# Two more sets of transposes sent through memory, in 1 KB runs, in a two-layer macaron block

## The chip, the cores and the metric

One core of a Trainium2 chip runs the whole kernel in one launch. The metric is the device time of that launch in microseconds (us). The runs come in one state (granted TensorE clock 1.0), so medians are compared directly.

## The reference

The input `x` is 2 batches of 512 rows of 256 numbers, f32. Three residual steps follow each other:

```
x = x + 0.5 * ffn(layernorm(x))          # first feed-forward
x = x + attention(layernorm(x))          # its own residual and a second layernorm lie inside
x = x + 0.5 * ffn(layernorm(x))          # second feed-forward, the same weights
ffn(h)       = fwht(silu(h W1^T) * (h W3^T)) W2^T        # hidden size 1024
attention(y) = y + concat(local, softmax(q k^T * scale + mask) value) project^T
local, value = halves of linear * gelu(pre_gelu);  q, k are 32 wide, the mask is causal with a slope
```

## The kernel before, in words

**Tiles and precision.** A batch `b` is 4 tiles (`NT`) of 128 rows. Products keep f32 accuracy by splitting each operand in a high part (a rounded copy, made by ScalarE) and a low part (operand minus high part, made by VectorE), and by running three matmuls in place of one (`three`, L1072 being the matmul of the helper `mm`). So nearly every tensor that TensorE reads passes ScalarE once and VectorE once.

**Steps.** `steps()` (L71 to L107) is a list written by hand. TensorE, ScalarE and VectorE each walk the same list in order, each doing its own part of a step, and wait for each other by semaphores. A step is (kind, layer, batch, index): `t` turns a normalized tile of rows into columns, `up` is a chunk of 128 hidden units (two times 6 matmuls of 512 columns, one pair of banks of the 4-bank PSUM `ring`), `had` the Hadamard mixing of weights, `down` the second matrix, `qk`, `loc` and `val` the products with `expand`, `score` the logits, `pt` the transposed exponentials, `vw` the value tile times its part of `project`, `out` the rest of the attention product. The kinds other than up, loc and val write to the 4-bank PSUM `acc`; the n-th such step takes bank n % 4, so it waits until the step four before it has been read out (`occupants`, `released_by`).

**The gate.** For up, loc and val, ScalarE applies Silu or Gelu (L625), VectorE multiplies (`gate`, L870, which frees the ring banks), ScalarE makes the high part (`gate_high`, L632) and VectorE the low part (`gate_low`, L876). High and low parts are held back until a later step; `HELD_THROUGH` and `deferred` say past which steps they may be held.

**Transposes.** Most tiles are turned by TensorE (`transposes`, L1112: two 128x128 transposes a tile into a bank of `acc`). Three groups, listed in `SHUFFLED`, go another way: the exponentials of both batches (`pt`, layer 0) and the last normalization, `t` of layer 2, batch 1. For these the SyncE queue (SP) issues `shuffle(group)` (L463 to L475): 16 DMAs that place the 32x32 blocks of each tile at their transposed places in `staged_blocks`, in runs of 128 B. VectorE then turns every 32x32 block in one instruction (`turn`, L969) at the point of the list that `TURNED_AFTER` names, and the high and low parts (L676 and L904 for a normalized tile, L709 and L1003 for a tile of exponentials) are made from that. A `t` tile of the first feed-forward of batch 1 (layer 0, batch 1) and of the second of batch 0 (layer 2, batch 0) is turned by TensorE.

**Order around the change.** First feed-forward: t(0,0), up(0,0) 0 to 5, t(0,1) tiles 0 and 1, up 6, t(0,1) tiles 2 and 3, up 7, then up(0,1). `ffn_normalize(0, 1)` writes the four normalized tiles of batch 1 after up(0,0,3) on VectorE; it waits for GpSimd's reciprocal roots (L513). Attention of batch 1: `qk`, loc(1,0), the four pt and four vw of batch 0 in turn, out 0 and 1, score 0 and 1 of batch 1, out 2, score 2 and 3, out 3, `ffn_normalize(1, 0)`, val(1,0), val(1,1), loc(1,1), t(2,0) tiles 0 to 2, vw(1,0), t(2,0) tile 3, vw(1,1). Second feed-forward: up(1,0,0), vw(1,2), vw(1,3), the pt of batch 1, up(1,0,1), the out steps of batch 1, and on.

**Queue of SP.** In order: all loads, the wait for the Hadamard pieces and the load of expand and project (L460, L461), then for each batch the copy of half the q and k rows (L483), with the shuffle of batch 0's exponentials ahead of batch 1's copy, the other two shuffles, and the stores (L490).

Of the kernel before, what the change touches and what calls it, by code (L numbers as in the profile page):

```python
# [69 lines left out]
def steps():  # L70
# [21 lines left out]
    def attention():  # L92
# [5 lines left out]
                + loc[0] + t[1] + val[0] + [("qk", 0, 1, 0)] + loc[1][:1] + alternate(pt[0], vw[0])  # L98
                + out[:2] + score[1][:2] + out[2:3] + score[1][2:] + out[3:] + val[1] + loc[1][1:] + t[0][:3]
                + vw[1][:1] + t[0][3:] + vw[1][1:2])  # L100

    def second_ffn():
        up, t, down = [tiles("up", 1, b, NC) for b in range(B)], tiles("t", 2, 1), tiles("down", 1, 0)
        return (up[0][:1] + tiles("vw", 0, 1)[2:] + tiles("pt", 0, 1) + up[0][1:2] + tiles("out", 0, 1) + up[0][2:]
                + down[:2] + t + down[2:] + up[1] + tiles("down", 1, 1))
# [11 lines left out]
                    ("score", 0, 1, 1): (("out", 0, 0, 0), ("out", 0, 0, 1)), ("score", 0, 1, 3): (("out", 0, 0, 2),)}  # L117
TURNED_AFTER = {("qk", 0, 1, 0): ("pt", 0, 0), ("up", 1, 0, 0): ("pt", 0, 1), ("down", 1, 0, 0): ("t", 2, 1)}
# [9 lines left out]
HELD_THROUGH = alternate(tiles("pt", 0, 0), tiles("vw", 0, 0, NT - 1)) + tiles("t", 2, 0, NT - 1) + tiles("vw", 0, 1, 1)  # L128
# [7 lines left out]
SHUFFLED = [("pt", 0, 0), ("pt", 0, 1), ("t", 2, 1)]  # L136
BLOCK = 32
BLOCKS = P // BLOCK

# [75 lines left out]
def build_macaron(nc, x_d, w13_d, w2_d, expand_d, proj_d, const_d, gb_d, pos_d, out_d):  # L215
    with ExitStack() as ctx:
# [28 lines left out]
        with nc.sbuf_tensor("staged_blocks", [P, sum(range(1, NT + 1)), P], F32) as staged:  # L245
            pass

        QKS = sb("qk_rows", [P, 2, S], F32R)
        sb("staged_rest", [P, sum(range(1, NT + 1)) * P - 2 * S])
# [51 lines left out]
        warm_done = sem("warm_done")  # L301
        blocks_moved = [sem(f"blocks_moved{n}") for n in range(len(SHUFFLED))]
        turned = sem("turned")
        pos_abs, pos_exp, pos_ln, pos_slope = sem("pos_abs"), sem("pos_exp"), sem("pos_ln"), sem("pos_slope")

        def logits(b, i):

            at = P * (b * sum(range(1, NT + 1)) + sum(range(1, i + 1)))
            return raw[:, at:at + (i + 1) * P]
# [40 lines left out]
        def shuffle_tiles(group):  # L350

            if group[0] == "pt":
                m = P * sum(range(1, NT + 1))
                return raw[:, group[2] * m:(group[2] + 1) * m].rearrange("p (m q) -> p m q", q=P)
            return normed[:, :, :].rearrange("p t (k q) -> p (t k) q", q=P)

        def transposed_probs(s):

            source = logits(*s[2:]) if shuffled(s) else acc_bank(s)[:, 0:(s[3] + 1) * P]
            return source.rearrange("p (j q) -> p j q", q=P)  # L360

        def filled(s):

            if shuffled(s):
                return turned, SHUFFLED.index(s[:3]) + 1
# [68 lines left out]
        def _(sp):  # L434
# [22 lines left out]

            for n in range(NC * D // SPLIT):
# [3 lines left out]
            def shuffle(group):  # L462

                n, tiles_in = SHUFFLED.index(group), shuffle_tiles(group)
                if group[0] == "pt":
                    sp.wait_ge(exp_ready, SOFT[(*group, NT - 1)] + 1)
                else:
                    sp.wait_ge(normed_ready, NORMED[(*group, NT - 1)] + 1)
                if n:
                    sp.wait_ge(turned, n)  # L470
                for i in range(BLOCKS):
                    for j in range(BLOCKS):
                        r, c = slice(i * BLOCK, (i + 1) * BLOCK), slice(j * BLOCK, (j + 1) * BLOCK)
                        sp.dma_start(staged[c, 0:tiles_in.shape[1], r], tiles_in[r, :, c])\
                            .then_inc(blocks_moved[n], 16)  # L475

# [7 lines left out]
            for group in SHUFFLED[1:]:  # L484
                shuffle(group)
# [102 lines left out]
        def _(act):  # L588
# [57 lines left out]
            def exponentials(b):  # L646
                for i in range(NT):
                    n = NT * b + i
                    act.wait_ge(logits_ready, n + 1)
                    row = logits(b, i)  # L650
# [649 lines left out]
```

## Time and profile before

| | us |
|---|---|
| median of 3 runs | 199.2 (199.13 to 199.37) |
| the profiled execution's own time | 199.04 |
| span of its instructions | 197.3 |
| TensorE matmul busy | 190.1 (96%) |
| VectorE busy | 135.8 (69%) |
| ScalarE busy | 95.9 (49%) |
| GpSimd busy | 51.5 (26%) |

Busy time is the union of an engine's instructions. A timeline row gives its start in us from the span's start, its length, the engine, the line, what it writes and reads, the count, and in brackets the idle time before it with what ended it. Merged rows overlap slightly, since the end of a matmul is modelled: the cost of a piece is best read as the distance between two starts.

### The profile page before, as it was taken

What the parts mean: (1) busy time and instruction counts of PE and PEld (TensorE: products, weight loads), DVE (VectorE), ACT (ScalarE), POOL (GpSimd) and SP (SyncE); (2) the same over time, 40 slices, a digit from 0 to 9 for tenths busy, and PEclk for the clock granted to TensorE, in tenths of its full rate; (3) what the DMA queues carried; (4) which work ended last, traced back from release to release, by engine and by line L of the source; (5) the groups of instructions that cost most, each with busy time, mean ns of one, the idle gap of its engine ahead of it and who ended that gap; (6) DMA issues with size and microseconds to landing.
All of it is one profiled execution on the core that took longest, in us unless ns stands there. A gap on an engine that the chain in (4) does not pass through costs nothing.

```text
span 197.3 us, 2966 instructions
## 1 busy us (share of the span) xinstructions
PE 190.1 (96%) x1005; PEld 160.7 (81%) x1005; DVE 135.8 (69%) x309; ACT 95.9 (49%) x189; POOL 51.5 (26%) x58
## 2 busy tenths in 40 slices
PE   7899999999999999999989999999999999999994
PEld 2598888888888888888878877998888888888894
DVE  2848777997869967688999765988646642455522
ACT  3367454959516763666793656611443203443200
POOL 3269696000369920199200200002000000000000
DMA  5990000063000020133200232000131110000011
GB/s 160 359 317 33 0 0 2 0 219 132 0 0 0 3 53 0 17 62 61 54 0 0 41 62 35 0 3 2 27 53 28 35 48 27 0 0 3 0 53 53
DMA packets 19935, 9.57 MB, mean 49 GB/s; under 512 B 15952, under 2 KB 18384, under 8 KB 19664
## 3 DMA queue, kind: packets, MB, share of 16 engines
q1 hardware_dynamic: 19472, 8.99, 16.6%
q10 hardware_dynamic: 448, 0.39, 0.6%
q8 instruction: 8, 0.13, 0.3%
q14 instruction: 7, 0.06, 0.1%
HBM read 5.97 MB, written 1.05 MB: 36 GB/s over the span
## 4 chain that ended last, share of the span: by engine, by line
PE 91%; DVE 5%; DMA 1%; ACT 1%; issue 1%; DVEq 0%
PE ring L1072 56%; PE acc L1072 33%; DMA residual<-x_in 1%; PE acc L1112 1%; DVE qk_rows L913 1%; DVE bn L789 1%; DVE hidden_T L876 1%; DVE w_prod_split L1007 1%; PE acc L1120 1%; ACT w_prod_split L714 0%; DVE probs_T L1003 0%; DVE gated L870 0%; ACT qk_rows L637 0%; DVE residual L953 0%; DVE mean_var L792 0%
## 5 line engine op out<-in xcount | busy, mean ns | idle before, releaser
L1072 PE MATMUL ring<-normed_T,w_split 128*128 128x512 f32 (+1 forms) x408 | 89.9, 378 | 0.6 <-DVE normed_T L904 0.3
L1072 PEld LDWEIGHTS ring<-normed_T,w_split 128*128 128x128 f32 x408 | 72.8, 188 | 14.8 <-issue 1.2
L625 ACT ACTIVATE gated<-ring 128x512 f32<-128x512 f32 x40 | 23.8, 597 | 50.7 <-PE ring L1072 49.2
L1072 PE MATMUL acc<-w_split,hidden_T 128*128 128x512 f32 (+1 forms) x247 | 45.3, 333 | 0.0
L1072 PEld LDWEIGHTS acc<-w_split,hidden_T 128*128 128x128 f32 x247 | 38.4, 189 | 5.6 <-DVE w_split L997 0.4
L870 DVE TENSOR_TENSOR gated<-gated,ring 128x512 f32<-128x512 f32 x34 | 23.3, 686 | 27.8 <-PE ring L1072 27.6
L876 DVE TENSOR_TENSOR hidden_T<-gated,hidden_T 128x512 fp32r<-128x512 f32 x32 | 22.9, 717 | 1.5 <-ACT hidden_T L632 1.1
L632 ACT ACTIVATE hidden_T<-gated 128x512 fp32r<-128x512 f32 x32 | 20.1, 628 | 5.7 <-DVE gated L870 5.6
L1072 PE MATMUL ring<-normed_T,expand_split 128*128 128x512 f32 x96 | 22.6, 391 | 0.0
L1072 PEld LDWEIGHTS ring<-normed_T,expand_split 128*128 128x128 f32 x96 | 17.8, 188 | 3.7
L947 DVE TENSOR_TENSOR residual<-residual,acc 128x256 f32<-128x256 f32 x24 | 9.9, 412 | 12.8 <-PE acc L1072 12.7
L513 POOL TENSOR_TENSOR rstd<-var_eps,minus_half 128x4 f32<-128x4 f32 x5 | 5.2, 1050 | 40.9 <-DVE var_eps L833 40.8
L1072 PE MATMUL acc<-proj_split,hidden_T 128*128 128x256 f32 x96 | 13.8, 286 | 1.5 <-DVE residual L953 1.1
L1072 PEld LDWEIGHTS acc<-proj_split,hidden_T 128*128 128x128 f32 x96 | 12.6, 191 | 2.3 <-DVE residual L953 1.3
L529 POOL TENSOR_SCALAR outer_norm<-residual,mean_var,rstd 128x256 f32<-128x256 f32 x8 | 12.1, 1514 | 0.2
L1072 PE MATMUL acc<-w_prod_split,probs_T 128*128 128x256 f32 x60 | 8.5, 283 | 0.0
L651 ACT ACTIVATE raw<-raw,soft_stats 128x128 f32<-128x128 f32 (+3 forms) x8 | 4.5, 558 | 7.8 <-DVE soft_stats L926 7.8
L541 POOL TENSOR_TENSOR w_split<-raw,w_split 128x512 fp32r<-128x512 f32 x5 | 6.5, 1299 | 6.6 <-ACT w_split L601 5.0
L956 DVE TENSOR_TENSOR residual<-residual,acc 128x256 f32<-128x256 f32 x16 | 6.7, 420 | 2.1 <-PE acc L1072 1.6
L676 ACT ACTIVATE normed_T<-acc 128x256 fp32r<-128x256 f32 x16 | 5.9, 382 | 4.1 <-PE acc L1112 2.0
L1072 PEld LDWEIGHTS acc<-w_prod_split,probs_T 128*128 128x128 f32 x60 | 7.8, 192 | 0.0
L575 POOL TENSOR_SCALAR position_bias<-position_bias,pos 128x512 f32<-128x512 f32 x1 | 2.4, 2394 | 19.7 <-DVE pos L858 19.7
(93 smaller groups left out, 196.9 us busy)
## 6 DMA issues: line engine op xcount, KB each, us to landing
raw<-w_in SPq DMA_DIRECT2D x7, 256.0 KB, 3.4
staged_blocks<-raw SPq DMA_DIRECT2D x32, 40.0 KB, 2.0
w_raw<-expand_in SPq DMA_DIRECT2D x1, 1152.0 KB, 5.0
w_raw<-w_in SPq DMA_DIRECT2D x1, 1024.0 KB, 6.5
out<-residual SPq DMA_DIRECT2D x8, 128.0 KB, 1.7
residual<-x_in SPq DMA_DIRECT2D x6, 128.0 KB, 6.1
w_raw<-proj_in SPq DMA_DIRECT2D x1, 512.0 KB, 6.3
normed<-normed SPq DMA_DIRECT2D x4, 128.0 KB, 2.2
```

The costliest lines, as they stand in the source:

```text
L513: nc.gpsimd.tensor_tensor(rstd[:, c], ve[:, c], minus_half[:], ALU.pow).then_inc(rstd_ready, 1)
L529: nc.gpsimd.tensor_scalar(outer[:, t % 2], X[:, b, t], mv[:, c, 0:1], rstd[:, c:c + 1], ALU.subtract, ALU.mult).then_inc(outer_ready, 1)
L541: nc.gpsimd.tensor_tensor(W13[:, c, 1], w13_raw[:, c % 4], W13[:, c, 0].bitcast(F32), ALU.subtract).then_inc(pool_w13_lo, 1)
L625: nc.scalar.activation(gated[:, n % GATE_BUFS], ring_bank(s), ACT.Silu if s[0] == "up" else ACT.Gelu).then_inc(act_ready, 1)
L632: nc.scalar.activation(gate_dst(s, 0), product_tile(s), ACT.Copy).then_inc(gate_hi, 1)
L651: nc.scalar.activation(row, row, ACT.Exp, scale=-1.0, bias=soft[:, n, 0:1], accum_out=soft[:, n, 1:2]).then_inc(exp_ready, 1)
L676: nc.scalar.activation(XT[:, b, 0, :, i * P:(i + 1) * P], src.rearrange("p (k m) -> p k m", k=KD), ACT.Copy).then_inc(xt_hi, 1)
L870: nc.vector.tensor_tensor(product_tile(s), gated[:, n % GATE_BUFS], ring_bank(s, 1), ALU.mult)\
L876: nc.vector.tensor_tensor(gate_dst(s, 1), product_tile(s), gate_dst(s, 0).bitcast(F32), ALU.subtract)\
L947: nc.vector.tensor_tensor(X[:, b, t], X[:, b, t], half, ALU.add).then_inc(x_half, 1)
L956: nc.vector.tensor_tensor(X[:, b, t], X[:, b, t], acc_bank(s)[:, 0:D], ALU.add).then_inc(x_done, 1)
L1072: return nc.tensor.matmul(out, stationary, moving, start=start, stop=stop)
```

## The change

It adds two groups to `SHUFFLED`: t(0,1) and t(2,0), so that TensorE turns neither. All five groups now go another way: 4 DMAs write the source area (32 rows each, in runs of 1 KB, or 1280 B for pt) to a buffer in DRAM, SP waits for them, and one DMA reads the buffer back, 128 rows of 4 or 5 KB, into the staging area; VectorE turns it. The normalizing and the exponential instructions write their result in block order. The normalization of batch 1 stands after up(0,0,2). t(0,1) is turned by VectorE after up(0,0,5), t(2,0) after vw(0,1,0). In the attention of batch 1 the vw of batch 0 come earlier and the pt are spread between out and score steps; the four vw of batch 1 stand together around t(2,0). The high and low parts of loc(1,0) are held longer, until ahead of out(0,0,3); those of val(1,1) come before the gate of loc(1,1).

```diff
-                + loc[0] + t[1] + val[0] + [("qk", 0, 1, 0)] + loc[1][:1] + alternate(pt[0], vw[0])
-                + out[:2] + score[1][:2] + out[2:3] + score[1][2:] + out[3:] + val[1] + loc[1][1:] + t[0][:3]
-                + vw[1][:1] + t[0][3:] + vw[1][1:2])
+                + loc[0] + t[1] + val[0] + [("qk", 0, 1, 0)] + loc[1][:1] + alternate(pt[0][:2], vw[0])
+                + out[:1] + pt[0][2:3] + out[1:2] + score[1][:2] + pt[0][3:] + out[2:3] + score[1][2:] + out[3:]
+                + val[1] + loc[1][1:]
+                + vw[1][:1] + t[0] + vw[1][1:])
...
-        return (up[0][:1] + tiles("vw", 0, 1)[2:] + tiles("pt", 0, 1) + up[0][1:2] + tiles("out", 0, 1) + up[0][2:]
+        return (up[0][:1] + tiles("pt", 0, 1) + up[0][1:2] + tiles("out", 0, 1) + up[0][2:]
...
-                    ("score", 0, 1, 1): (("out", 0, 0, 0), ("out", 0, 0, 1)), ("score", 0, 1, 3): (("out", 0, 0, 2),)}
-TURNED_AFTER = {("qk", 0, 1, 0): ("pt", 0, 0), ("up", 1, 0, 0): ("pt", 0, 1), ("down", 1, 0, 0): ("t", 2, 1)}
+                    ("score", 0, 1, 3): tiles("out", 0, 0, NT - 1)}
+TURNED_AFTER = {("up", 0, 0, 5): ("t", 0, 1), ("qk", 0, 1, 0): ("pt", 0, 0), ("vw", 0, 1, 0): ("t", 2, 0),
+                ("up", 1, 0, 0): ("pt", 0, 1), ("down", 1, 0, 0): ("t", 2, 1)}
...
-HELD_THROUGH = alternate(tiles("pt", 0, 0), tiles("vw", 0, 0, NT - 1)) + tiles("t", 2, 0, NT - 1) + tiles("vw", 0, 1, 1)
+HELD_THROUGH = (tiles("pt", 0, 0) + tiles("vw", 0, 0) + tiles("out", 0, 0, NT - 1) + tiles("score", 0, 1)
+                + tiles("vw", 0, 1, 1))
+SPLIT_BEFORE = (("loc", 0, 1, 1),)
...
-SHUFFLED = [("pt", 0, 0), ("pt", 0, 1), ("t", 2, 1)]
+SHUFFLED = [("t", 0, 1), ("pt", 0, 0), ("pt", 0, 1), ("t", 2, 0), ("t", 2, 1)]
...
+            def shuffle(group):
+                n, stage = SHUFFLED.index(group), staging_area(group)
+                if group[0] == "pt":
+                    sp.wait_ge(exp_ready, SOFT[(*group, NT - 1)] + 1)
+                else:
+                    sp.wait_ge(normed_ready, NORMED[(*group, NT - 1)] + 1)
+                    stage_free(group)
+                area = written_area(group)
+                for i in range(BLOCKS):
+                    rows = slice(i * BLOCK, (i + 1) * BLOCK)
+                    sp.dma_start(bounce[n][:, :, i].rearrange("j r x -> r j x"),
+                                 area[rows].rearrange("r (j x) -> r j x", j=BLOCKS)).then_inc(blocks_out[n], 16)
+                sp.wait_ge(blocks_out[n], 16 * BLOCKS)
+                sp.dma_start(stage, bounce[n].rearrange("j r i x -> (j r) (i x)")).then_inc(blocks_moved[n], 16)
+
+            shuffle(("t", 0, 1))
             for n in range(NC * D // SPLIT):
                 sp.wait_ge(*w2s_piece(n))
...
             def turn(group):
...
+                dve.wait_ge(blocks_moved[n], 16)
+                nc.vector.transpose(blocked(turned_area(group)), blocks_outermost(staging_area(group)))\
+                    .then_inc(turned[n], 1)
...
-                if pending and not deferred(s):
+                if pending and s not in HELD_THROUGH and (s in SPLIT_BEFORE or not deferred(s)):
                     gate_low(pending)
...
-                if s == ("up", 0, 0, 3):
+                if s == ("up", 0, 0, 2):
                     ffn_normalize(0, 1)
```

## Rows read from the trace of the kernel before

**Rows 1.** The page: engine shares, and the chain that ended last by engine.

```profile
PE 190.1 (96%) x1005; PEld 160.7 (81%) x1005; DVE 135.8 (69%) x309; ACT 95.9 (49%) x189; POOL 51.5 (26%) x58
PE 91%; DVE 5%; DMA 1%; ACT 1%; issue 1%; DVEq 0%
```

**Rows 2.** Timeline of TensorE: up(0,0,6), and up(0,0,7) to up(0,1,2).

```profile
25.36 3.00 PE L1072 MATMUL ring<-normed_T,w_split 128*128 128x512 f32 x12
...
28.55 11.19 PE L1072 MATMUL ring<-normed_T,w_split 128*128 128x512 f32 x48
```

**Rows 3.** Timeline of TensorE from out(0,0,2) to up(1,0,1).

```profile
102.59 0.39 PE L1072 MATMUL acc<-qk_rows 128*128 128x256 f32 x1 [0.23 <-DVE w_prod_split L1007]
...
104.04 0.98 PE L1072 MATMUL acc<-proj_split,hidden_T 128*128 128x256 f32 x6 [1.06 <-DVE residual L953]
...
108.49 8.39 PE L1072 MATMUL ring<-normed_T,expand_split 128*128 128x512 f32 x36
116.72 0.82 PE L1112 MATMUL acc<-const,normed 128*128 128x128 f32 x6
117.29 0.61 PE L1072 MATMUL acc<-proj_split,hidden_T 128*128 128x256 f32 x3
...
118.33 0.62 PE L1072 MATMUL acc<-proj_split,hidden_T 128*128 128x256 f32 x3 [0.43 <-DVE hidden_T L876]
...
120.31 2.97 PE L1072 MATMUL ring<-normed_T,w_split 128*128 128x512 f32 x12 [0.33 <-DVE normed_T L904]
123.12 1.59 PE L1072 MATMUL acc<-proj_split,hidden_T 128*128 128x256 f32 x12
124.55 2.91 PE L1072 MATMUL ring<-normed_T,w_split 128*128 128x512 f32 x12
```

**Rows 4.** Timelines of GpSimd and VectorE around the normalization of batch 1.

```profile
18.62 1.04 POOL L513 TENSOR_TENSOR rstd<-var_eps,minus_half 128x4 f32<-128x4 f32 x1
21.01 1.37 DVE L804 TENSOR_SCALAR normed<-residual,mean_var,rstd 128x256 f32<-128x256 f32 x4
...
25.86 0.68 DVE L876 TENSOR_TENSOR hidden_T<-acc,hidden_T 128x512 fp32r<-128x512 f32 x1
26.46 0.41 DVE L904 TENSOR_TENSOR normed_T<-acc,normed_T 128x256 fp32r<-128x256 f32 x1
26.79 0.68 DVE L876 TENSOR_TENSOR hidden_T<-acc,hidden_T 128x512 fp32r<-128x512 f32 x1
```

**Rows 5.** DMA: time to landing of stores and row copies, and the load of expand and project.

```profile
out<-residual SPq DMA_DIRECT2D x8, 128.0 KB, 1.7
L483 SPq DMA_DIRECT2D normed<-normed x4: 508/522/545, 70.0 to 95.5; - x4
normed<-normed SPq DMA_DIRECT2D x4, 128.0 KB, 2.2
w_raw<-expand_in SPq DMA_DIRECT2D x1, 1152.0 KB, 5.0
w_raw<-proj_in SPq DMA_DIRECT2D x1, 512.0 KB, 6.3
40.31 0.33 SPq L460 DMA_DIRECT2D w_raw<-expand_in  x1
40.68 0.43 SPq L461 DMA_DIRECT2D w_raw<-proj_in  x1
```

**Rows 6.** The turn of t(2,1), and its high parts on ScalarE.

```profile
L969 DVE STREAM_TRANSPOSE normed<-staged_blocks x1: 1237/1237/1237, 152.4 to 152.4; 128x1024 f32<-128x1024 f32 x1
153.71 1.34 ACT L676 ACTIVATE normed_T<-normed 128x256 fp32r<-128x256 f32 x4 [1.97 <-DVE normed L969]
```

**Rows 7.** Windows (length, then PE, PEld, DVE, ACT, POOL busy); VectorE's last normalization there.

```profile
97.00:113.20 16.20, 14.91 (x103) 13.72 (x102) 14.36 (x42) 10.23 (x23) 1.03 (x1) 1.00 0.08 14
111.81 1.38 DVE L804 TENSOR_SCALAR normed<-residual,mean_var,rstd 128x256 f32<-128x256 f32 x4 [1.15 <-POOL rstd L513]
```

**Rows 8.** Timeline of TensorE at the start of the kernel.

```profile
1.40 4.13 PE L1072 MATMUL ring<-warm 128*128 128x512 bf16 x10 [1.40 <-POOL warm L497]
```

More of the change, by code:

```diff
@@ L244, in build_macaron @@
         HID = sb("hidden_T", [P, HIDDEN_SLOTS, 2, S], F32R)
-        with nc.sbuf_tensor("staged_blocks", [P, sum(range(1, NT + 1)), P], F32) as staged:
+        with nc.sbuf_tensor("staged_blocks", [P, 2 * S], F32) as staged:
             pass
         QKS = sb("qk_rows", [P, 2, S], F32R)
-        sb("staged_rest", [P, sum(range(1, NT + 1)) * P - 2 * S])
         gated = sb("gated", [P, GATE_BUFS, S])
@@ L301, in build_macaron, with half_rows, logits, blocked @@
         warm_done = sem("warm_done")
+        bounce = [nc.dram_tensor(f"bounce{n}", [BLOCKS, BLOCK, BLOCKS, (TRIANGLE if g[0] == "pt" else KD * NT) * BLOCK],
+                                 F32, kind="Internal").ap() for n, g in enumerate(SHUFFLED)]
+        blocks_out = [sem(f"blocks_out{n}") for n in range(len(SHUFFLED))]
         blocks_moved = [sem(f"blocks_moved{n}") for n in range(len(SHUFFLED))]
[L303 removed]
+        turned = [sem(f"turned{n}") for n in range(len(SHUFFLED))]
         pos_abs, pos_exp, pos_ln, pos_slope = sem("pos_abs"), sem("pos_exp"), sem("pos_ln"), sem("pos_slope")
[L306 to L309 removed]
+        def half_rows(n):
+            return raw[:, n * TRIANGLE * P:(n + 1) * TRIANGLE * P]
+        def logits(i):
+            at = P * sum(range(1, i + 1))
+            return half_rows(0)[:, at:at + (i + 1) * P]
+        def blocked(columns):
+            return columns.rearrange("p (m j c) -> p m j c", j=BLOCKS, c=BLOCK)
+        def blocks_outermost(area):
+            return area.rearrange("p (j m c) -> p m j c", j=BLOCKS, c=BLOCK)
+        def exponential_area(b):
+            return half_rows(1) if b else att_raw[:, 0:TRIANGLE * P]
+        def exponential_blocks(b, i):
+            first = sum(range(1, i + 1))
+            return blocks_outermost(exponential_area(b))[:, first:first + i + 1]
         def w13_split(c):
@@ L456, in _, with stage_free @@
                 load_w13(c)
+            def stage_free(group):
+                _, f, b = group
+                if f == 2:
+                    sp.wait_ge(*filled(("score", 0, 1, NT - 1)))
+                for before in [g for g in SHUFFLED[:SHUFFLED.index(group)] if g[0] == "t"][-1:]:
+                    sp.wait_ge(*filled((*before, 0)))
+            def shuffle(group):
[13 more added lines that the diff above has]
+            shuffle(("t", 0, 1))
             for n in range(NC * D // SPLIT):
```

58 lines of the change are left out of this document (25 added, 33 removed).

## The prediction

> **What bounds the kernel now.** I read the page's shares first, then the chain, then TensorE's timeline for its gaps, and last what VectorE does at each gap. TensorE is busy 96% of the span and the chain is 91% TensorE [rows 1]. The reader is to see that a microsecond taken from TensorE's own list comes off the end, and that one in which TensorE waits is put on. Between 8 us and the last matmul it waits four times only: 0.23, 1.06, 0.43 and 0.33 us [rows 3], 2.05 us together, all on VectorE and all inside the attention of batch 1. So the change can gain the transposes it removes and at most these waits. Against that stands a new chain: normalize, write to DRAM, wait, read back, turn, split. I price this chain first, since all the rest hangs on it.
>
> **The round trip T**, from the last normalized tile to the staged blocks. Four writes of 128 KB each: the next issue follows after 0.37 us (expand, then project) to 0.52 us (the copies between halves of the partitions), and each lands 1.7 us (a store) or 2.2 us (a copy) after its own issue [rows 5]. The last write is in at 3 x 0.37 + 1.7 = 2.8 us at best, at 3 x 0.52 + 2.2 = 3.8 us if it behaves like the copies. A write here reads 32 partitions, fewer than either, so I take 3.7. Reading 512 KB back: expand's 1152 KB took 5.0 us from its issue at 40.31 us, so it was in at 45.3; project's 512 KB behind it was in at 40.68 + 6.3 = 47.0 [rows 5]. So 512 KB cost 1.67 us of streaming, 307 KB per us. Taking 640 KB off the first gives 5.0 - 2.1 = 2.9 us; had the load streamed at 400 KB per us, it would be 3.4. I take 3.1. With two wake-ups of SP and VectorE (0.1 to 0.2 us together), T is 5.8 at the least, 7.0 as taken. The upper end: if a DMA slows down as its source gets narrower, and the step from stores to copies (1.7 to 2.2, half the partitions) repeats with larger steps, the four queue at 1.1 us each and T is 9.
>
> On this the Trainium skill has a rule that speaks against the change: "Advanced Engine Details and Errata", DMA Bandwidth Details, has each of the 16 ports into SBUF tied to 8 partitions, at 27.2 GB/s each. By it a write from 32 partitions has few ports, and as an estimate from that page 128 KB over four ports needs 1.2 us, which would put T near 9. The copies over 64 partitions landing 0.5 us after the stores [rows 5] point its way without proving it.
>
> **First place: t(0,1).** Removed from TensorE: 8 transposes. Six of them take 117.29 - 116.72 = 0.57 us [rows 3], so eight take 0.76. Up(0,1,0) began at 28.55 + 2.73 = 31.3 us: 48 matmuls take 11.19 us and 12 take 3.00, so a chunk of 12 adds (11.19 - 3.00)/3 = 2.73 [rows 2]. Without the transposes TensorE asks for it at 30.5. It needs all four low parts.
> - The normalization stands one step earlier. The roots are made at 18.62 + 1.04 = 19.66 [rows 4], so the four instructions (1.37 us, as now [rows 4]) end at 21.07 instead of 22.38: a gain of 1.3 us for the chain. The gate of up 3 comes 1.2 us later behind them; TensorE needs that bank only two chunks later, so this costs nothing. Writing in block order I take as free, and so for the exponentials and the turn: the rows show the same elements and types, none in this order. A third more would be 0.4 us for each of the two, nothing less is to be had.
> - Blocks staged: 21.07 + 7.0 = 28.1. VectorE arrives at the turn at 25.86 + 0.6 = 26.46 [rows 4], and stands there 1.6 us. Queued behind it: the low part of up 5, the gate of up 6 (its matmuls end near 28) and all tiles of t(0,1); for the last of these TensorE waits.
> - The turn takes 1.24 us [rows 6]: 29.3.
> - Behind it, in list order: high and low part of tile 0 (0.4 until VectorE can start, then 0.35), low part of up 5 (0.6), tile 1 (0.35), gate of up 6 (0.6), tile 2 (0.35), then ScalarE must make up 6's high part out of the gate (0.45 us more of waiting), its low part (0.6), tile 3 (0.4). The sum is 4.1 to 4.2 us; an instruction of 512 columns takes VectorE 26.46 - 25.86 = 0.60 us, a tile 26.79 - 26.46 = 0.33 [rows 4]. So 33.5, TensorE starts at 33.6.
>
> The place costs 33.6 - 31.3 = 2.3 us, with TensorE waiting 3.1 us. For other T it costs T - 4.7. It can't go below 26.46 + 1.24 + 4.2 + 0.1 - 31.3 = 0.7 us, whatever the DMA does, as VectorE reaches the turn no sooner. After it TensorE has no gap until 102 us, so nothing is given back.
>
> **Second place: the vw, pt, out order.** The waits of 0.23 and 1.06 us ahead of score 1 and out 2 [rows 3] go: VectorE now makes the low parts of vw 2 and 3 and the sum of out 0 before those of pt 2 and 3, and holds back the low part of loc(1,0) (0.6 us). So val(1,0) starts at 107.2 instead of 108.49. What is late next is VectorE: from 97.0 to 113.2 it is busy 14.36 of 16.2 us, of the rest 1.15 us are the wait for the roots ahead of the normalization [rows 7], which stays. It has the same work in another order, the held low part still ahead of out 3. So the normalization of batch 0 ends at 111.81 + 1.38 = 113.2 as now, and the gate of val(1,0) at 113.9, while loc(1,1) wants that bank at 107.2 + 5.46 = 112.7. TensorE waits 1.2 us there, and loc(1,1) ends at 116.65, as before (116.72, [rows 3]). The 1.29 us are gained and lost again. Bounds: 0 to 1.29.
>
> **Third place: t(2,0) and the vw of batch 1.** Removed: 8 transposes, again 0.76 us, and the waits of 0.43 (the low part of val(1,1) now comes before the gate of loc(1,1)) and 0.33 us [rows 3]. The four vw, 24 matmuls at (124.55 - 123.12)/12 = 0.12 [rows 3], run from 116.65 to 119.5. Then up(1,0,0) needs t(2,0): 113.2 + 7.0 = 120.2 staged (the read of the exponentials' shuffle, issued at about 112, is over by then), VectorE free for the turn at about 118.95 (the first vw ends at 117.4, its high part at 117.75, ScalarE's high part of loc(1,1) at 118.3, the low part 0.6 later), so it waits; turned at 121.5; four high parts (1.34 us, 0.1 after the turn [rows 6]) and the last low part give 123.4. Up(1,0,0) runs from 123.5 to 126.3 (123.12 - 120.31 = 2.81 us [rows 3]), and up(1,0,1) follows at once, the other vw being done. Before it was at 124.55 [rows 3]. So this place costs 1.75 us, T - 5.25 in general, and 0.4 us at least, by VectorE's 118.95. TensorE waits 4.0 us. The exponentials of batch 1, turned at 127 to 128.5, have their first low part at 129 and are asked for at 129.8: no wait.
>
> **Hidden.** The faster shuffles of pt and t(2,1) (4 and 1 issues for 16) bring nothing: their blocks lay ready before the turn already, and no wait for them stands in the gaps of rows 3. The exponentials into another area cost the same work.
>
> **Sum.** 2.3 + 0 + 1.75 = 4.05 us, on the profiled execution's own 199.04: 203.1 us. The median of the runs is 0.16 higher: 203.2.
>
> **Rivals.**
> - *A short round trip.* T near 6: places one and three cost 1.3 and 0.75, so 201.2. For it: the stores land in 1.7 us. Against: none of them reads 32 partitions. Chance 0.22.
> - *The narrow writes queue.* T near 9: 4.3 + 3.75, so 207.2. For it: the copies are slower than the stores. Chance 0.08.
> - *The clock falls in a wait.* The kernel opens with 10 matmuls of 512 columns in 4.13 us, 0.41 each, where 12 of 512 take 2.73, 0.23 each [rows 2, 8]. If a wait of 3 or 4 us brings this back, about 4 us run at nearly half the rate (which would be 1.2 GHz of the 2.4; the granted clock of the whole span reads 1.0) and 1.8 us are lost each time: 205 with one, 206.8 with two. The longest wait now is 1.06 us, which says nothing. "TensorE: Matmul & The Clock Gate" of the Trainium skill, HAM oscillation, has the clock fall back when the engine idles. Chance 0.12.
> - *Not slower.* The lead of place two survives: VectorE ends the normalization 1.29 us earlier, at 111.9, and is free for the turn at 117.66. Then place three gains 0.9 us (turned 118.9, up(1,0,0) from 120.9 to 123.7), while place one costs its 0.7: 199.0 on the median's scale, and a little less if VectorE's steps pack tighter. It decides at a T of 5.4 and below. For it: 1.8 us of the window in rows 7 are idle on VectorE. Against: 1.15 of these are the roots, and T of 5.4 is below my least. Chance 0.10.
> - The forecast itself, T between 6.3 and 8.5, has 0.48.
>
> **How the numbers follow.** The forecast's own range is 201.7 to 205.5. The range for 8 in 10 takes in the short trip and one fall of the clock: 199.9 to 206.0. A difference of 0.2% (0.4 us) is what a measurement can tell. Faster 0.07, within it 0.05, slower 0.88.
>
> **What would show it.** Right: TensorE waits of about 3 us at 30.5 and 4 us at 119.5 for normed_T (L904's successor), VectorE and ScalarE waiting ahead of both turns for DMA; the waits of 0.23 and 1.06 gone and one of about 1.2 us for the gate near 112.7; TensorE busy about 1.5 us less. Wrong: the turn of t(0,1) starting at 26.5 with no wait (T below 5.4), or the normalization ahead of val(1,0) ending well before 113.2 plus the 2.3 us that all behind the first place is late.

## The result, and the profile after

The changed kernel takes 212.75 us (median of 6 runs, 212.15 to 213.97) against 199.16 us (6 runs): a ratio of 1.069, 95% interval 1.066 to 1.071. Slower was forecast, but 203.2 us with a range to 206.0. The loss is 13.6 us where 4.05 were worked out, so the direction held and the size did not. The mean granted clock, 1.0 in the profiled execution of the kernel before, is 0.968 in all six runs of the changed one.

The page of the changed kernel, its span, busy times, the clock granted to TensorE in 40 slices (9 is 90% or more), the chain:

```profile
span 211.2 us, 2906 instructions
PE 194.5 (92%) x989; PEld 163.0 (77%) x989; DVE 139.9 (66%) x311; ACT 95.7 (45%) x189; POOL 51.2 (24%) x58
PEclk9999999799999999999999969589999999999999
PE 69%; DMA 10%; DVE 9%; ACT 4%; issue 3%; POOL 3%; SPq 1%; DVEq 0%; ACTq 0%
```

TensorE is busy 4.4 us longer than before, though 16 transposes are gone, and the chain, 91% TensorE before [rows 1], is now 69% TensorE and 10% DMA. Two things are there, then: waits, and matmuls that take longer. The row of the clock has three dips.

The timeline of TensorE in the changed kernel, at the places that differ:

```profile
23.23 8.45 PE L1119 MATMUL ring<-normed_T,w_split 128*128 128x512 f32 x36 [1.05 <-DVE acc L917]
35.38 10.07 PE L1119 MATMUL ring<-normed_T,w_split 128*128 128x512 f32 x36 [3.70 <-DVE normed_T L951]
...
112.56 5.63 PE L1119 MATMUL ring<-normed_T,expand_split 128*128 128x512 f32 x24
120.35 4.44 PE L1119 MATMUL ring<-normed_T,expand_split 128*128 128x512 f32 x12 [2.16 <-DVE gated L917]
124.59 3.22 PE L1119 MATMUL acc<-proj_split,hidden_T 128*128 128x256 f32 x24
132.94 8.42 PE L1119 MATMUL ring<-normed_T,w_split 128*128 128x512 f32 x24 [5.13 <-DVE normed_T L951]
141.20 0.88 PE L1119 MATMUL acc<-proj_split,hidden_T 128*128 128x256 f32 x6
```

Up(0,1,0) starts at 35.38 us instead of 31.3 [rows 2]. After it the same 36 matmuls take from 35.38 to 45.29, 9.9 us, where three chunks are 8.3 at the rate before. Loc(1,1) is 12 matmuls: 4.24 us, where 2.73 is the rate. The two chunks from 132.94 take 8.26 us for about 5.5. The windows show the clock meanwhile (length, busy time of PE, PEld, DVE, ACT, POOL, the granted clock, the share of the DMA engines, and GB/s):

```profile
31.70:35.40 3.70, 0.02 (x1) 0.05 (x1) 3.34 (x8) 2.40 (x6) 0.87 (x1) 1.00 0.01 2
35.40:38.00 2.60, 2.60 (x8) 2.06 (x9) 2.50 (x5) 1.53 (x3) 0.00 (x0) 0.67 0.00 0
38.00:40.00 2.00, 2.00 (x6) 1.57 (x6) 0.42 (x1) 0.70 (x2) 0.00 (x0) 0.58 0.00 0
40.00:42.00 2.00, 2.00 (x10) 1.62 (x9) 1.93 (x4) 0.61 (x2) 0.00 (x0) 1.00 0.00 0
...
122.50:124.60 2.10, 2.10 (x7) 1.61 (x6) 0.00 (x0) 0.37 (x1) 0.00 (x0) 0.50 0.88 302
...
133.00:135.00 2.00, 2.00 (x5) 1.61 (x6) 0.79 (x3) 1.10 (x1) 0.00 (x0) 0.50 0.00 0
```

The clock reads 1.00 (2.4 GHz) while TensorE waits the 3.70 us, goes to half (0.50, the level of 1.2 GHz) about 0.9 us after it has begun again, and reads 1.00 again from 40 us. Behind the wait of 2.16 us it falls in the same way, about 1.3 us after the matmuls have begun; in the wait of 5.13 us it falls before its end, to 0.50 at 132 us. The run with the waits filled, below, tests whether the waits are the reason.

The ledger, from the distances between starts on TensorE in both profiled executions:

| stretch | before | after | added |
|---|---|---|---|
| start to up(0,1,0) | 31.3 | 35.4 | 4.1 |
| up(0,1,0) to the first had step | 8.3 | 9.9 | 1.6 |
| to the end of loc(1,1) (its followers start at 116.72 and 124.59) | 77.15 | 79.3 | 2.15 |
| to the first out step of batch 1 (127.30 and 141.20) | 10.6 | 16.6 | 6.0 |
| to the end | 70.0 | 70.0 | 0.0 |

The ledger says where TensorE stands later, not what made it late. The turn of t(2,0) waits for DMA, and what it waits for starts with the normalization, on VectorE:

```profile
118.32 1.38 DVE L850 TENSOR_SCALAR normed<-residual,mean_var,rstd 128x256 f32<-128x256 f32 x4 [1.14 <-POOL rstd L555]
...
128.73 1.25 DVE L1016 STREAM_TRANSPOSE normed<-staged_blocks 128x1024 f32<-128x1024 f32 x1 [2.18 <-DMA staged_blocks<-bounce]
...
131.10 0.69 DVE L923 TENSOR_TENSOR hidden_T<-gated,hidden_T 128x512 fp32r<-128x512 f32 x1 [0.15 <-ACT hidden_T L674]
131.71 1.09 DVE L951 TENSOR_TENSOR normed_T<-normed,normed_T 128x256 fp32r<-128x256 f32 x3
```

So the path to up(1,0,0) is normalization (done at 119.70 us), round trip, turn and split, and loc(1,1), with the wait ahead of it and its slow matmuls, lies beside it: it ended at 124.6, and TensorE then stood from 127.8 to 132.94. Along this path the 13.9 us are: up(0,1,0) 4.1 late, slow matmuls behind it 1.6, the normalization of batch 0 0.8 later still (its end against the had step: 74.4 us, 73.6 before), from there to up(1,0,0) 13.2 us instead of 7.1, and to the first out step 1.3 more.

The rows of the other engines at the first place, changed kernel (timelines of GpSimd, VectorE and SP):

```profile
19.14 1.04 POOL L555 TENSOR_TENSOR rstd<-var_eps,minus_half 128x4 f32<-128x4 f32 x1
20.16 1.29 POOL L583 TENSOR_TENSOR w_split<-raw,w_split 128x512 fp32r<-128x512 f32 x1
```

```profile
20.22 2.35 DVE L850 TENSOR_SCALAR normed<-residual,mean_var,rstd 128x256 f32<-128x256 f32 x4 [0.82 <-POOL rstd L555]
...
29.40 1.25 DVE L1016 STREAM_TRANSPOSE normed<-staged_blocks 128x1024 f32<-128x1024 f32 x1 [1.78 <-DMA staged_blocks<-bounce]
```

```profile
22.60 1.78 SPq L509 DMA_DIRECT2D bounce<-normed  x4
26.21 0.34 SPq L512 DMA_DIRECT2D staged_blocks<-bounce  x1
...
114.22 2.97 SPq L509 DMA_DIRECT2D bounce<-raw  x4
119.24 0.34 SPq L512 DMA_DIRECT2D raw<-bounce  x1
119.73 1.81 SPq L509 DMA_DIRECT2D bounce<-normed  x4
125.28 0.34 SPq L512 DMA_DIRECT2D staged_blocks<-bounce  x1
```

The round trip of t(0,1), from the end of the normalization at 22.57 to the turn at 29.40, is 6.8 us: 3.6 for the writes, then 3.2 for the read. That of t(2,0) starts at 119.70 and ends at 128.73 (the turn), 9.0 us: its writes are issued half a microsecond behind the 640 KB read of the exponentials, and its own read goes out 5.55 us later instead of 3.6.

The normalization took 2.35 us for four instructions that took 1.37 before [rows 4]. In the kernel before it began at 21.01, after GpSimd's instruction was over (19.64 + 1.29 = 20.93); here it begins at 20.22, 0.06 us after the same instruction has begun.

### The profile page after: what moved, and what is told of

It is laid out like the page before. It is cut to its first block, busy times and chain, and to the rows that moved or that the text cites. A ratio compares the mean times of both kernels' runs of the same rounds, so it can differ in the third digit from the quotient of the medians.

```text
span 211.2 us, 2906 instructions
## 1 busy us (share of the span) xinstructions
PE 194.5 (92%) x989; PEld 163.0 (77%) x989; DVE 139.9 (66%) x311; ACT 95.7 (45%) x189; POOL 51.2 (24%) x58
## 4 chain that ended last, share of the span: by engine, by line
PE 69%; DMA 10%; DVE 9%; ACT 4%; issue 3%; POOL 3%; SPq 1%; DVEq 0%; ACTq 0%
PE ring L1119 40%; PE acc L1119 28%; DMA staged_blocks<-bounce 3%; DMA bounce<-normed 3%; DMA raw<-w_in 2%; DVE normed L850 2%; DVE normed_T L951 1%; POOL w_split L583 1%; DVE normed L1016 1%; DMA residual<-x_in 1%; SPq L509 1%; ACT raw L694 1%; POOL rstd L555 1%; ACT hidden_T L674 1%; PE acc L1159 1%
## 5 line engine op out<-in xcount | busy, mean ns | idle before, releaser
L1119 PE MATMUL ring<-normed_T,w_split 128*128 128x512 f32 (+1 forms) x408 | 94.0, 391 | 10.1 <-DVE normed_T L951 8.8
L1119 PEld LDWEIGHTS ring<-normed_T,w_split 128*128 128x128 f32 x408 | 75.9, 196 | 26.5 <-issue 10.1
L1119 PE MATMUL ring<-normed_T,expand_split 128*128 128x512 f32 x96 | 24.3, 410 | 2.2 <-DVE gated L917 2.2
L1119 PEld LDWEIGHTS ring<-normed_T,expand_split 128*128 128x128 f32 x96 | 18.6, 197 | 6.4 <-DVE gated L917 2.6
L1119 PE MATMUL acc<-proj_split,hidden_T 128*128 128x256 f32 x96 | 13.2, 286 | 0.0
L719 ACT ACTIVATE normed_T<-normed 128x256 fp32r<-128x256 f32 x12 | 4.4, 407 | 10.6 <-DVE normed L1016 10.6
L850 DVE TENSOR_SCALAR normed<-residual,mean_var,rstd 128x256 f32<-128x256 f32 x16 | 6.6, 467 | 2.5 <-POOL rstd L555 2.5
```

The lines of the kernel that those rows point to most:

```text
L719: nc.scalar.activation(XT[:, b, 0, :, i * P:(i + 1) * P], src.rearrange("p (k m) -> p k m", k=KD), ACT.Copy).then_inc(xt_hi, 1)
L850: nc.vector.tensor_scalar(out, rows, mv[:, n, 0:1], scale, ALU.subtract, ALU.mult).then_inc(normed_ready, 1)
L1119: return nc.tensor.matmul(out, stationary, moving, start=start, stop=stop)
```

## The experiments

All times are medians, of four runs where nothing else is said; the kernel before ran beside each set on the same chip at 199.06 to 199.23 us. Traces are of one execution each.

### One or both groups back on TensorE

The group is taken out of `SHUFFLED`, `TURNED_AFTER` and SP's list; for t(0,1) the normalization goes back behind up(0,0,3).

```diff
-SHUFFLED = [("t", 0, 1), ("pt", 0, 0), ("pt", 0, 1), ("t", 2, 0), ("t", 2, 1)]
+SHUFFLED = [("pt", 0, 0), ("pt", 0, 1), ("t", 2, 0), ("t", 2, 1)]    # no_t01
+SHUFFLED = [("t", 0, 1), ("pt", 0, 0), ("pt", 0, 1), ("t", 2, 1)]    # no_t20
+SHUFFLED = [("pt", 0, 0), ("pt", 0, 1), ("t", 2, 1)]                 # neither
```

> The changed kernel with t(0,1) turned by TensorE again, its normalization back after up(0,0,3). Theory W (the exposed round trips and what follows from them make the loss, each at its own place, and nothing is given back behind it): the wait of 1.05 us for the gate of up 3, the wait of 3.70 us ahead of up(0,1,0) and the slow stretch behind it (1.7 us) go, 0.7 us of transposes come back: 212.75 - 5.7 = 207.0 us. Rival B (TensorE is behind anyway, so that what is saved here is waited for later, at the second and third place): under 2 us gained, over 210.7.

Measured 204.91 us, 7.8 less than the changed kernel. More than expected: beside the 5.7 us of the first place, the writes of the exponentials' shuffle were issued in 1.80 us here and not in 2.97, SP was ready before the normalization, and t(2,0) came round in 7.8 instead of 9.0 us; TensorE waited 3.95 us for it, not 5.13. Over five traces the trip is longer the closer its writes follow the issue of the exponentials' read: 7.8 us with 1.50 us between them (here and in the run with the waits filled), 8.8 with 0.69 (the run with the normalization where it was), 9.0 with 0.49 (the changed kernel) and 9.3 with 0.46 (the run with the table). Why the exponentials' writes take longer in some traces is open: one slow issue (1.67 us) stands in the changed kernel's, but the table run has no such issue and the longest trip.

> The changed kernel with t(2,0) turned by TensorE again, all four vw of batch 1 still around it. Theory W: the wait of 5.13 us and the slow stretch behind it (2.7 us) go, 0.8 us of transposes come back: 212.75 - 7.0 = 205.7 us; the wait for the gate ahead of loc(1,1) (2.2 us) stays. Rival B: VectorE's list is what is late in this place, not the DMA, so the low parts of t(2,0) come hardly earlier: over 209.

Measured 206.10 us, 6.65 less. Theory W holds at this place too. The four runs are two pairs: 205.20 and 205.53 with a granted clock of 0.992, 206.67 and 207.03 with 0.983. Here no round trip is waited for behind loc(1,1), so its slow matmuls (4.08 us in the profiled run, of the slower pair) count in full.

> The changed kernel with both groups turned by TensorE; left of the change are the order of vw, pt and out, the held low part, and the way through DRAM for the other three groups. Theory W: both savings add up, 212.75 - 5.7 - 7.0 = 200.0 us: the two waits gone (1.67 us) are lost at the gate ahead of loc(1,1), 2.2 us and slow matmuls behind it. My forecast's second place said no difference to the kernel before: 199.2. A rival in which the order alone is a gain: 198 or less.

Measured 200.85 us (7 runs), ratio to the kernel before 1.006 (1.002 to 1.009). The seven runs are in two heaps, 199.21, 199.33, 199.34 and 200.85, 200.90, 201.09, 201.30. The profiled one is of the upper heap, and shows the wait of 2.16 us with slow matmuls behind it:

```profile
106.81 5.63 PE L1118 MATMUL ring<-normed_T,expand_split 128*128 128x512 f32 x24
114.60 4.62 PE L1118 MATMUL ring<-normed_T,expand_split 128*128 128x512 f32 x12 [2.16 <-DVE gated L916]
119.06 0.87 PE L1118 MATMUL acc<-proj_split,hidden_T 128*128 128x256 f32 x6
```

```profile
115.00:117.00 2.00, 2.00 (x7) 1.57 (x6) 1.50 (x4) 0.81 (x2) 0.00 (x0) 0.57 0.29 118
```

Loc(1,1) takes 4.46 us here, 1.7 more than at the full clock, which is the distance between the heaps. The lower heap is the one in which the clock held: the mean granted clock of its three runs is 1.000, that of the four upper ones 0.991. With the clock held, then, the new order costs nothing, 199.3 against 199.2 us, as the forecast's second place had it; its wait ahead of loc(1,1) costs 1.7 us by the clock in four runs of seven.

The two groups together are worth 11.9 us of the 13.6; singly 7.8 and 6.65, which adds to 14.45. The faster round trip of t(2,0) in the run without t(0,1), 1.2 us, is counted in the first alone and falls away with the second. Medians of runs with two clock readings blur the rest, and it stays open.

### The waits filled with matmuls

```diff
+            def fill(s, count):
+                for _ in range(count):
+                    mm(acc_bank(s), warm[:, 0:P], warm[:], True, True)
...
+                if s == ("up", 0, 1, 0):
+                    fill(("t", 0, 0, 0), 15)
+                if s == ("loc", 0, 1, 1):
+                    bank_free(("vw", 0, 1, 0))
+                    fill(("vw", 0, 1, 0), 9)
+                if s == ("up", 1, 0, 0):
+                    bank_free(("out", 0, 1, 0))
+                    fill(("out", 0, 1, 0), 22)
                 bank_free(s)
```

> The changed kernel with matmuls of zeros (512 columns, bf16, result never read) put into the three waits of TensorE: 15 ahead of up(0,1,0), 9 ahead of loc(1,1), 22 ahead of up(1,0,0). It alters no wait of another engine. Theory C (the matmuls behind each wait run slow because TensorE stood, 1.7 + 1.5 + 2.7 us): the slow stretches go, the granted clock reads 1.0 throughout, 212.75 - 5.9 = 206.9 us. Rival D (the stretches are slow because their operands come from memory that DMA and VectorE are using just then): no gain, 212.7 or a little more.

Measured 207.56 us, 5.2 less, with the mean clock at 0.999 to 1.000. TensorE is given more to do and the kernel gets 5.2 us faster. Its timeline:

```profile
31.52 3.41 PE L1119 MATMUL acc<-warm 128*128 128x512 bf16 x15
35.39 8.45 PE L1119 MATMUL ring<-normed_T,w_split 128*128 128x512 f32 x36 [0.45 <-DVE normed_T L951]
```

Up(0,1,0) starts at 35.39, as without the filling (35.38), so the wait itself is as long; only the 36 matmuls behind it are back to 8.28 us (the had step starts at 43.67). The two chunks behind the third place take 5.53 us, not 8.26. Theory C holds, D falls: the DMAs and VectorE did the same work. Not all of the 5.2 is the clock, though. In the profiled executions, 5.6 us apart, 1.6 and 2.7 us are matmuls back at full speed at the first and third place, and 1.2 us are a shorter round trip of t(2,0), 7.8 for 9.0 us. The filling did alter a wait of another engine: with batch 1 earlier by 1.6 us, SP had 1.50 us instead of 0.49 between the exponentials' read and the writes of t(2,0). The 1.5 us of loc(1,1) came back too, but do not add, as that step lies beside the path.

### The normalization of batch 1 where it was

```diff
-                if s == ("up", 0, 0, 2):
+                if s == ("up", 0, 0, 3):
                     ffn_normalize(0, 1)
```

> The changed kernel with the normalization of batch 1 back after up(0,0,3), t(0,1) still through DRAM. Theory P (the path runs through normalization, DMA and turn, and the four instructions took 2.35 instead of 1.37 us only because they ran beside GpSimd's): they take 1.4 us again and end as early as now, the wait of 1.05 us goes, but that of 3.70 grows by as much, so 212.4 to 212.8 us. Rival (the wait of 1.05 us is a loss of its own): 211.7.

Measured 212.97 us, no difference: the median lies inside the changed kernel's spread, and a gain of 1 us, the rival's, is not there. The wait of 1.05 us is gone and that ahead of up(0,1,0) is 5.34 instead of 3.70. The VectorE rows:

```profile
21.40 1.84 DVE L850 TENSOR_SCALAR normed<-residual,mean_var,rstd 128x256 f32<-128x256 f32 x4
30.11 1.25 DVE L1016 STREAM_TRANSPOSE normed<-staged_blocks 128x1024 f32<-128x1024 f32 x1 [3.48 <-DMA staged_blocks<-bounce]
```

Theory P holds in its main part: the path runs through normalization, round trip and turn. One detail of it does not: GpSimd's instruction came later in this run (20.82 to 22.11), so it still lay over the first part of the normalization, which took 1.84 us. Over the traces the length follows that overlap: 1.37 us with none, 1.45 to 1.84 with a part, and 2.33 to 2.35 where both begin together. The whole excess is in the first of the four instructions: in the changed kernel it takes 1.38 us and the others 0.40, and it ends at 21.60, 0.15 us behind GpSimd's. It isn't the new block order that costs, as the four take 1.38 us together for t(2,0), where GpSimd is idle, and the run with the old order of the elements (the last one below) has 1.83 beside GpSimd.

The Trainium skill, "SBUF — State Buffer", Who interferes with whom, says that VectorE in a two-port mode, which its `tensor_scalar` can enter, contends with GpSimd for one pair of ports, and that the second to issue blocks until the first is done. The rows agree in this: 0.98 us of standing in the first instruction, beside a GpSimd instruction of 1.29 us that began 0.06 us earlier. That these instructions ran in such a mode, no run here shows.

### The table of the exponential ahead of its wait

```diff
                     if b and i == 0:
+                        nc.scalar.activation(pos[:, 2:3], pos[:, 1:2], ACT.Exp, scale=-1.0).then_inc(pos_exp, 1)
                         act.wait_ge(pt_lo, NT)
```

The first wait of ScalarE for logits moves behind the new instruction.

> The changed kernel with one small exponential (128x1, result unused) on ScalarE ahead of its wait for the low parts of batch 0's pt, so that the table of the exponential is loaded before the wait, not behind it. Theory E (this new wait, which my forecast left out, made the exponentials late and through them the held high part of loc(1,0), the normalization and the gate ahead of loc(1,1)): exponentials end 0.9 us earlier, VectorE's wait of 0.68 us goes, the wait ahead of loc(1,1) falls from 2.16 to 1.5, the time to 211.3 us. Rival (VectorE's own list sets the normalization, as my forecast had it): under 0.3 us.

Measured 212.58 us, 0.2 less and within the spread. The wait ahead of loc(1,1) fell to 1.37 us and VectorE's of 0.68 us is gone. The end of the normalization of batch 0, 120.23 us, is 73.65 us behind the had step: 0.8 less than in the changed kernel, and what it was before. So theory E is right about what happens in the second place. The time does not show it. The timeline of TensorE:

```profile
35.67 11.08 PE L1122 MATMUL ring<-normed_T,w_split 128*128 128x512 f32 x36 [3.70 <-DVE normed_T L954]
46.58 1.09 PE L1122 MATMUL acc<-w_prod_split,hadamard 128*128 128x512 f32 x4
...
120.88 3.02 PE L1122 MATMUL ring<-normed_T,expand_split 128*128 128x512 f32 x12 [1.37 <-DVE gated L920]
133.99 7.07 PE L1122 MATMUL ring<-normed_T,w_split 128*128 128x512 f32 x24 [7.22 <-DVE normed_T L954]
```

In this execution the 36 matmuls behind the wait of 3.70 us took 10.91 us instead of 9.91 and had begun 0.3 us later, so the 0.8 us were spent before the second place; the round trip took 9.3 us for 9.0, and the two chunks of the third place 6.9 for 8.3. The clock held behind the wait of 1.37 us, loc(1,1) ended 1.5 us sooner against its start, and TensorE then waited 7.2 us for t(2,0) instead of 5.1: what is saved at loc(1,1) is waited for. Whether the earlier normalization is worth its 0.8 us at the end, this run leaves open.

### The shuffles of SP in another order

```diff
-            for group in (("pt", 0, 1), ("t", 2, 0), ("t", 2, 1)):
+            for group in (("t", 2, 0), ("pt", 0, 1), ("t", 2, 1)):
```

> The changed kernel with the shuffle of t(2,0) put ahead of that of batch 1's exponentials in SP's list. Theory Q (the round trip of t(2,0) took 9.0 us instead of the 6.8 of t(0,1), because its writes stand behind the 640 KB read of the exponentials): it falls to about 7, the wait ahead of up(1,0,0) from 5.1 to about 3, the time to 210.6 us, or to 208 if the clock then holds. Rival (the t writes are slow by themselves, or late because the normalization is): no change, 212.7. The exponentials come later, by about 7 us, and are needed only 13 us later.

Measured 211.75 us (210.90 to 212.47), 1.0 less. The round trip fell from 9.0 to 8.0 us, not to 7: the writes took 3.6 as with t(0,1), but now the exponentials' writes are issued right behind the read of t(2,0), and that took 4.4 instead of 3.45.

```diff
+                if group == ("pt", 0, 1):
+                    sp.wait_ge(blocks_moved[SHUFFLED.index(("t", 2, 0))], 16)
                 n, stage = SHUFFLED.index(group), staging_area(group)
```

> As the run with the two shuffles swapped (211.75 us), and SP starts the exponentials' shuffle only when the read of t(2,0) has landed, so that no other DMA is under way between the normalization and the turn. Theory Q (what is left above 6.8 us in its round trip, 8.0 there, is the writes of the exponentials beside its read): the round trip is 6.8 to 7.0, the wait ahead of up(1,0,0) 3.0 us, the time 210.7 us, less if the clock holds. Rival (a second round trip is slower for another reason): 8.0 stays, 211.7.

Measured 210.29 us, 2.5 below the changed kernel. SP and VectorE:

```profile
120.30 1.75 SPq L511 DMA_DIRECT2D bounce<-normed  x4
123.89 0.34 SPq L514 DMA_DIRECT2D staged_blocks<-bounce  x1
127.33 1.79 SPq L511 DMA_DIRECT2D bounce<-raw  x4
```

```profile
118.89 1.38 DVE L852 TENSOR_SCALAR normed<-residual,mean_var,rstd 128x256 f32<-128x256 f32 x4 [1.14 <-POOL rstd L557]
127.34 1.25 DVE L1018 STREAM_TRANSPOSE normed<-staged_blocks 128x1024 f32<-128x1024 f32 x1 [1.81 <-DMA staged_blocks<-bounce]
```

From 120.27 to 127.34, 7.1 us. Theory Q holds: the 2.2 us above t(0,1)'s round trip were other DMAs of the same queue. In the changed kernel they lie ahead of and beside its writes (5.55 us for 3.6), the read taking 3.45 us there and here; the 0.9 us beside the read were made by the swap. The wait ahead of up(1,0,0) is 4.75 us in this trace and not 3.0, since the clock held at loc(1,1) in this execution (3.02 us long) although the wait before it was 2.15, and TensorE came sooner. Of the 2.5 us a part is the clock: the runs have 0.975 (209.36 and 209.95 us) and 0.967 (210.63 and 211.01), and the profiled one, of the second pair, is 1.9 us shorter than the changed kernel's.

### Both at once, and with an earlier normalization

> The run before this one with zero matmuls in the three waits as in the run that filled them (15, 9 and here 13). Theory: both effects are separate and add: 207.56 - 2.1 = 205.5 us, clock 1.0 throughout. Rival (with the shorter wait the clock would have held anyway, or the filling hides the shorter trip): 206.5 or more.

Measured 207.21 us (206.79 to 208.16): only 0.35 below the run with the waits filled, where 2.1 were expected. The clock is at 1.000 in two of the four runs, 206.79 (the profiled one) and 206.85 us, and at 0.992 in the others, 207.56 and 208.16: 13 matmuls leave a wait of 2.16 us ahead of up(1,0,0), and the clock may have fallen behind it in these two, of which there is no trace. At the full clock the gain is 0.7 us. The round trip of t(2,0) is 7.3 us. Against the filled run up(1,0,0) starts only 0.8 us sooner, at 129.32 for 130.13, and of that 0.3 us were there before the third place. The 2.1 was worked out from the 9.0 us of the changed kernel, but in the filled run, SP's issues being early, the trip was already down to 7.8 us:

```profile
118.14 1.77 SPq L509 DMA_DIRECT2D bounce<-normed  x4
122.39 0.34 SPq L512 DMA_DIRECT2D staged_blocks<-bounce  x1
```

```profile
116.73 1.38 DVE L850 TENSOR_SCALAR normed<-residual,mean_var,rstd 128x256 f32<-128x256 f32 x4 [1.15 <-POOL rstd L555]
125.92 1.25 DVE L1016 STREAM_TRANSPOSE normed<-staged_blocks 128x1024 f32<-128x1024 f32 x1 [2.55 <-DMA staged_blocks<-bounce]
```

These are SP's and VectorE's rows of the filled run, from 118.11 (the end of the normalization) to 125.92. Half a microsecond was left to gain there. The rival's number was met: the two effects do not add, since most of what keeping the DMAs apart saves had been saved.

> The run before this one, with the table of the exponential loaded early and the parts of loc(1,0) held past out(0,0,3), and 3 zero matmuls ahead of loc(1,1) and 15 ahead of up(1,0,0). Both groups still go through DRAM. Theory W (the end is set by normalization, round trip, turn, parts; so an earlier normalization, and only that, moves the third place): the normalization of batch 0 ends 1.2 us earlier and all behind it with it, 204.3 us. Rival (a TensorE-side limit comes in between): 205.5. Either way it stays slower than the kernel before: the two exposed round trips cost 5 us that no order of these steps hides.

```diff
-HELD_THROUGH = (tiles("pt", 0, 0) + tiles("vw", 0, 0) + tiles("out", 0, 0, NT - 1) + tiles("score", 0, 1)
+HELD_THROUGH = (tiles("pt", 0, 0) + tiles("vw", 0, 0) + tiles("out", 0, 0) + tiles("score", 0, 1)
```

The other edits of this run are the table's and those of the shuffles kept apart, above, with 15, 3 and 15 matmuls in the waits.

Measured 205.40 us (204.97 to 207.38, the profiled one being the slowest, with a clock of 0.992), 1.8 less than the run before it, 1.4 if only runs with the clock at 1.000 are compared. The normalization ends at 116.73 instead of 117.81. So an earlier normalization does move the end, though several edits stand together here. The slow profiled run shows a fourth length of wait with a fall, 1.99 us:

```profile
128.52 7.30 PE L1124 MATMUL ring<-normed_T,w_split 128*128 128x512 f32 x24 [1.99 <-DVE normed_T L956]
```

With all of this, both groups through DRAM, the kernel stays 3.4% (3.0 to 3.8) slower than before.

### The order without the transposes

> Both groups turned by TensorE again as in the run without either, with the t and vw of batch 1 in the order of the kernel before, the table loaded early, and the parts of loc(1,0) held past out(0,0,3) too, so that VectorE has nothing of them ahead of the normalization. Theory O (the new order is a gain of 1.7 us that is lost at the gate ahead of loc(1,1), and to the slow clock behind that wait): the wait falls from 2.16 to about 0.9, the clock stays at 1.0, 198.0 us, better than both kernels. Rival (something else of VectorE takes its place): 199.2 or more.

Measured 198.37 us, ratio 0.996 (0.994 to 0.997): 0.8 us less than the kernel before, and under the changed one. The waits are 0.77 us ahead of loc(1,1) and 0.92 us for a low part of t(2,0), the clock reads 1.00 in every window around them.

> The kernel before with the new order alone: vw of batch 0 ahead of the later pt, the pt between out and score steps, the statistics together, the parts of loc(1,0) held past out(0,0,3), those of val(1,1) ahead of loc(1,1), the t and vw of batch 1 in the old order with all vw before up(1,0,0). No transposes are moved, the shuffles stay between SBUF places by 16 DMAs. Theory O (the gain of the run with 198.37 us is the order, the way through DRAM has no part in it): 198.2 us. Rival (it needs the quicker shuffle or the freed banks): 199.2.

```diff
-                + loc[0] + t[1] + val[0] + [("qk", 0, 1, 0)] + loc[1][:1] + alternate(pt[0], vw[0])
...
+                + loc[0] + t[1] + val[0] + [("qk", 0, 1, 0)] + loc[1][:1] + alternate(pt[0][:2], vw[0])
+                + out[:1] + pt[0][2:3] + out[1:2] + score[1][:2] + pt[0][3:] + out[2:3] + score[1][2:] + out[3:]
+                + val[1] + loc[1][1:] + t[0][:3] + vw[1][:1] + t[0][3:] + vw[1][1:])
```

Measured 198.32 us (12 runs), ratio 0.997 (0.996 to 0.998). The same gain without DRAM, so theory O holds: it is the order, with the longer holding of parts that belongs to it. TensorE:

```profile
113.25 3.02 PE L1074 MATMUL ring<-normed_T,expand_split 128*128 128x512 f32 x12 [0.79 <-DVE gated L872]
118.85 2.42 PE L1074 MATMUL acc<-proj_split,hidden_T 128*128 128x256 f32 x18 [0.93 <-DVE normed_T L906]
```

Score 0 to out 2 of batch 0 have no wait left, those of 0.23 and 1.06 us [rows 3] being gone, and of the 1.7 us gained there 0.7 are kept.

## Why the prediction was wrong, point by point

- **That TensorE's time is the kernel's time** held as bookkeeping: the 13.9 us between the spans are found in its list row by row, none behind 141 us. It misleads at loc(1,1), where what TensorE loses lies beside the path.
- **The round trip T of 7.0 us**: 6.8 for t(0,1), 7.1 for t(2,0) alone. The writes from 32 partitions took 3.6 us where 3.7 stood in the sum. The forecast's estimate from the port rule of the Trainium skill ("Advanced Engine Details and Errata", DMA Bandwidth Details), a T near 9, is not borne out by these two; the 9.0 of t(2,0) went away with the other DMAs.
- **First place, 2.3 us forecast, 5.7 found.** Up(0,1,0) is 4.1 us late. The failed term is the normalization: 21.07 forecast, 22.57 found, of which 0.98 us is the overlap with GpSimd, made by moving the instructions ahead, and 0.5 the roots being later in this execution. I took the row's 1.37 us along to a place where another engine was at work. From the turn on it was 0.4 us slower than worked out, the trip 0.2 faster. "This costs nothing" for the gate of up 3 was wrong too (1.05 us of waiting), though the late run shows that it cost nothing at the end, as without it the wait further on is longer (5.34 us for 3.70). The rest, 1.6 us, is the clock.
- **Second place, 0 forecast, 0.8 found on the path, 2.15 in TensorE's list.** The gain of 1.29 us came, even 1.67. It was to be lost again at the gate ahead of loc(1,1) by a wait of 1.2 us; it was 2.16. I had missed the added wait of ScalarE for the low parts of batch 0's pt: it held ScalarE 3.6 us and put the table load behind it, so the exponentials ended late, and VectorE waited 0.68 us for the high part of loc(1,0) behind them. The row in the list of waits names it:

```profile
ACT L694 <- DVE probs_T L1050: 3.6, 1, 3.6
```

- **Third place, 1.75 us forecast, 6.0 found.** "The read of the exponentials is over by then" was a failed step: it was issued 0.5 us ahead of the writes of t(2,0), which cost 2.0 us. From the turn to up(1,0,0) it was 4.2 us and not 3.3: the parts of loc(1,1), which the forecast had ahead of the turn, come behind it (VectorE's at 131.10). Then 2.7 us of slow clock.
- **The clock, left out of the sum and given a chance of 0.12 and 1.8 us a time**, is the largest failed term. It fell three times in the profiled execution, for 1.6, 1.5 and 2.7 us by the distances; 4.3 of these lie on the path, and the 1.5 of loc(1,1) do not. The price was near, the chance was not. I had the waits of 3 and 4 us in the forecast itself and asked only whether they would bring the slow stretch back, when the profile had nothing but waits of up to 1.06 us to say. "TensorE: Matmul & The Clock Gate" of the Trainium skill, HAM oscillation, has the clock fall back when TensorE waits between pieces of work. The falls at all three waits of 2.16 to 5.13 us agree with it.
- **The rival in which it ends not slower** never came near: its own condition, T of 5.4, was not met.
- **Hidden shuffles** of pt and t(2,1) brought nothing, as said: no wait for their blocks, and the last 70 us are the same length.

So of the 9.9 us missed, 4.3 are the clock, 2.0 the DMAs in each other's way, 1.5 the normalization at the first place, 0.9 the parts behind the turn of t(2,0), 0.8 the missed wait of ScalarE, and 0.3 the rest of the first place. The direction was right by the mechanism forecast, two exposed round trips of about 7 us, which cost their time at both places; the size was not.

## What to carry to other kernels

A transfer out and back costs about 7 us here, where the eight transposes it removes are worth 0.8: it pays only where that long lies between producer and consumer, counted in the chain of instructions and not in busy time. A microsecond of slow matmuls counts only where TensorE does not wait for something else right behind them. When a forecast has TensorE waiting 2 us or more, price the slow matmuls behind the wait in the forecast itself, and test with idle matmuls in the wait, which costs a few lines. And before a duration is carried to another place, look at what the other engines and the queue do there.

## What was not expected of the hardware

- The clock fell behind a wait of 2.16 us in some executions and not in others of similar wait (2.15 us, loc(1,1) at the full 3.02), and the run with neither group falls in two heaps 1.7 us apart, with mean clocks of 1.000 and 0.991. It fell behind 1.99 us once. Behind waits of 0.77, 0.79 and 1.37 us it held, in one trace each. The same wait of 3.70 us cost 1.6 us in one trace and 2.6 in another.
- Four VectorE instructions of 128x256 f32 took 1.37 us alone and 2.35 us when begun beside a GpSimd instruction of 1.29 us; all of the excess was in the first.
- Writing 512 KB from SBUF to DRAM by 4 DMAs of 32 partitions took 3.6 us from issue to landing, and reading them back 3.2 us; beside other DMAs of the same queue 5.55 and 4.4 us were seen.
